# Where the value products of an attention group stand in the matmul stream

### Which function is being tuned?

```python
h = gamma * rmsnorm(x) + beta                      # gamma, beta from the condition
q, k, v = split(h @ W_q.T), split(h @ W_k.T), split(h @ W_v.T)
attn = softmax(scale * einsum('bnqd,bnkd->bnqk', q, k))
o = einsum('bnqk,bnkd->bnqd', attn, v)             # the value product of the change
x = x + alpha * (merge(o) @ W_o.T)
x = x + alpha2 * swiglu(gamma2 * rmsnorm(x) + beta2)
out = (layernorm(x) * weight + bias + shift) * weight + bias
```

### Which lines change?

In a group's schedule, key tile 0 was multiplied in slots 5, 9, 13, 17 and key tile 1 in slots 6, 10, 14, 18. Now both are multiplied in slots 6, 10, 14, 18, tile 0 first. Nothing else changes: the same matmuls, operands and signals.

```diff
-                    if s > GRP and (s - 1) % GRP < TT and has(i):
-                        weighted_values((s - 1) // GRP - 1, (s - 1) % GRP, i, p)
+                    if s > GRP and (s - 1) % GRP == 1 and has(i):
+                        for t in range(TT):
+                            weighted_values((s - 1) // GRP - 1, t, i, p)
                     if not first:
                         dense(s, i, p)
```

### Where does the old version spend its time?

One profiled execution on the slowest core, in us unless ns is written; L12 is line 12 of the kernel. 1 busy time (PEld: TensorE's weight loads), 2 busy tenths in 40 slices (PEclk: granted clock), 3 DMA queues, 4 the chain that ended last, 5 costly groups with the idle time before them and its releaser, 6 DMA issues.

```text
span 718.5 us, 14999 instructions
## 1 busy us (share of the span) xinstructions
PE 676.5 (94%) x5494; PEld 551.6 (77%) x5494; DVE 445.9 (62%) x901; ACT 360.5 (50%) x866; POOL 290.8 (40%) x355
## 2 busy tenths in 40 slices
PE   5569899999999999999999999999999999999994
PEld 4547666666776666666666659999999999999994
DVE  6264476656655765576656634666666676776765
ACT  2305466556655665566556663444444444444431
POOL 7110131323132313231322013667666777776653
PEclk9757799999999999999999999999999999999998
DMA  5794875788678768886687101011111111111110
GB/s 129 149 163 108 104 148 140 132 124 162 142 125 120 154 145 133 122 160 131 114 125 136 25 9 53 1 38 44 50 44 45 38 36 36 36 36 36 37 37 30
DMA packets 63591, 64.66 MB, mean 90 GB/s; under 512 B 6056, under 2 KB 59944, under 8 KB 63560
## 3 DMA queue, kind: packets, MB, share of 16 engines
q1 hardware_dynamic: 63560, 64.25, 46.6%
HBM read 42.60 MB, written 21.04 MB: 89 GB/s over the span
## 4 chain that ended last, share of the span: by engine, by line
PE 72%; DMA 17%; DVE 5%; SPq 4%; issue 1%; ACT 1%; POOL 1%; DVEq 0%; POOLq 0%
PE bank L752 47%; DMA qs<-nmt 12%; PE bank L967 11%; PE bank L982 6%; DMA qk_scratch<-kn 3%; PE bank L815 3%; PE bank L931 3%; SPq L293 3%; PE bank L849 1%; SPq L302 1%; DMA ks<-qk_scratch 1%; PE bank L781 1%; DMA w_stage<-in_attn_w 1%; DVE neg_max L647 1%; PE bank L796 1%
## 5 line engine op out<-in xcount | busy, mean ns | idle before, releaser
L647 DVE TENSOR_REDUCE neg_max<-bank 128x2 f32<-128x512 f32 x256 | 172.9, 688 | 125.1 <-PE bank L931 123.6
L505 ACT ACTIVATE prob<-bank 128x512 f32<-128x512 f32 x256 | 151.3, 600 | 127.9 <-PE bank L967 127.0
L752 PE MATMUL bank<-xn,w_ffn 128*128 128x256 f32 x1536 | 200.5, 280 | 0.0
L752 PEld LDWEIGHTS bank<-xn,w_ffn 128*128 128x128 f32 x1536 | 187.5, 188 | 0.0
L967 PE MATMUL bank<-qs,ks 64*128 64x256 f32 x512 | 121.1, 323 | 13.9 <-DMA qs<-nmt 11.9
L435 POOL TENSOR_TENSOR qs<-prob,qs 128x256 fp32r<-128x256 f32 x128 | 101.5, 793 | 80.1 <-ACT qs L566 78.3
L931 PE MATMUL bank<-ks,qs 48*128 48x256 f32 x512 | 122.5, 331 | 6.1 <-DMA ks<-qk_scratch 3.6
L967 PEld LDWEIGHTS bank<-qs,ks 64*128 64x128 f32 x512 | 78.6, 191 | 57.6 <-issue 37.6
L571 ACT ACTIVATE prob<-bank 128x256 f32<-128x256 f32 x128 | 49.0, 383 | 138.1 <-PE bank L752 138.1
L752 PE MATMUL bank<-w_ffn,qs 128*128 128x256 f32 x768 | 107.4, 278 | 1.2 <-POOL qs L435 1.1
L931 PEld LDWEIGHTS bank<-ks,qs 48*128 48x128 f32 x512 | 78.0, 195 | 29.6 <-issue 12.7
(11 more groups left out here) (77 smaller groups left out, 690.9 us busy)
## 6 DMA issues: line engine op xcount, KB each, us to landing
qs<-qk_scratch SPq DMA_DIRECT2D x96, 128.0 KB, 4.7
ks<-qk_scratch SPq DMA_DIRECT2D x96, 128.0 KB, 6.2
qk_scratch<-qn SPq DMA_DIRECT2D x16, 512.0 KB, 3.1
qk_scratch<-kn SPq DMA_DIRECT2D x16, 512.0 KB, 2.9
crow<-cond_rows SPq DMA_DIRECT2D x16, 384.0 KB, 3.8
x_sb<-in_x SPq DMA_DIRECT2D x16, 256.0 KB, 3.6
out<-v SPq DMA_DIRECT2D x16, 256.0 KB, 2.2
w_stage<-in_ffn_w SPq DMA_DIRECT2D x12, 256.0 KB, 3.6
```

The lines of the kernel that those rows point to most:

```text
L505: sc.activation(prob[:, s % RING, :, :], st[s % 2][:].rearrange("p (t q) -> p t q", t=TT), ACT.Exp, scale=SCALE).then_inc(exp_done[s], 1)
L647: ve.reduce_max(neg_max[:, h // HH, c:c + TT], mx[h % 2][:].rearrange("p (t k) -> p t k", t=TT), AX.X, negate=True).then_inc(max_done[h], 1)
L752: op = te.matmul(out, lhs(l, k), rhs(r, k), start=start and k == 0 and n == 0, stop=stop and k == tiles - 1 and n == 2)
```

### What were the times without the change?

| | before |
|---|---|
| median of 3 runs | 733.54 us (723.63 to 736.23) |
| profiled execution, span | 718.5 us |
| TensorE matmul busy | 676.5 us (94%) |
| VectorE / ScalarE / GpSimd busy | 445.9 / 360.5 / 290.8 us |
| value products (L982), busy | 82.2 us, 1024 instructions |
| chain that ended last, by engine | PE 72%, DMA 17%, DVE 5%, SyncE queue 4% |
| of it, DMA `qs<-nmt` (the maxima) | 12% |
| stretch 110 to 380 us: matmul busy, DMA share | 265.03 of 270 us, 0.76 |

### What was predicted before the run?

Two nearly tied phase 1 loops, TensorE's stream and the keys-store-gathers-maxima path, were taken to bound the kernel. 2.6 us over about 13 steps plus about 1 us in each of the last two gave 4.6 us saved: 729 us, range 717 to 736.

### Did it help?

Slower: a run takes 1.2% more time than it did.

| | before | changed |
|---|---|---|
| median of 22 runs | 731.43 us (720.64 to 736.23) | 739.60 us (729.16 to 751.83) |
| ratio, 95% interval | | 1.0116 (1.0073 to 1.0159) |
| measured again, beside the experiments | 723.57 us (717.16 to 739.72, 13 runs) | 739.78 us (731.23 to 747.03, 4 runs) |
| once more, beside the control run | 728.30 us (716.46 to 742.94, 13 runs) | |
| profiled execution, span and mean granted clock | 718.5 us, 0.962 | 750.0 us, 0.916 |

The changed kernel is slower by 1.2% there, and by 2.4% (1.4% to 3.4%) beside the experiments. All ratios are taken without the slow executions of either kernel, the medians with them. The first profile of the changed kernel fell in its longest execution, so what follows is read from the second one, of 729.3 us, the shortest of its four.

The account below looks back on a forecast made before the run.

Parts of the forecast that it names:

- Two loops nearly tied: Phase 1: TensorE's stream, and a loop from slot 8 through keys, store, six gathers and maxima issue to the next slot 0.
- most of the gain lost behind the gathers: Slots 8 to 13: about 1.0 of 1.2 us gained there is lost, as earlier maxima would queue behind the gathers.
- 1.2 us a step out of TensorE's stream: Phase 1 step of some 23.6 us: the merge saves TensorE 1.2 us; were TensorE the only limit, 16 steps give 19 us.
- six changes of tile shape: Slots 5 and 13 lose one change each, slots 9 and 17 two each, at an estimated 0.20 us per change.
- 0.2 us a step left at the end: Slots 5 and 6, ahead of slot 8: 0.2 us gained in about 13 steps, 2.6 us in all.
- 1 us in each of the last two steps: Last two steps, which gather nothing: about 1 us gained in each, part of the 4.6 us total.
- 1.0 us of TensorE's gain: Gain between slot 8 and the transposed maxima of slot 13, about 1.0 us a step, expected not to reach the end.
- scores held up by the merged block: Strongest slower case: a merged block's 16 instructions delay scores, exp or maxima run dry, 0.3 us a step, about 738 us.

Follow-up runs that it names:

- control run: Kernel before (two blocks) with 8 extra matmuls at the end of slot 19, ahead of the wait for the maxima: 722.76 us, 1.0033 of the kernel before.

### Why was the prediction wrong?

The prediction said 729 us, a small gain, with 717 to 736 us as its range; 739.60 us was measured, a loss of 1.2%.

**The cause.** Merging the two value-product blocks shortened TensorE's stream by 0.79 us a step, but the step's length is set by another path: keys, store, gathers, maxima. TensorE therefore stood idle longer ahead of slot 0, 1.54 us on average in place of 0.50 us, and behind four such waits its granted clock fell from 2.4 to 1.2 GHz for 7 to 10 us. From 92 to 432 us it was low for 30.7 us against 3.4 us before. The experiment that shows it: with 8 needless matmuls put into that wait, and the merged blocks kept, the kernel took 724.41 us in place of 739.78 us, level with the kernel before (723.57 us). With the same 8 matmuls the two-block kernel took 722.76 us, 1.0033 of the kernel before, so what they take off the merged kernel is for the most part what the merge had cost. Between executions that were granted the same clock some 2 to 4 us are left to the merged kernels that nothing here explains.

**Two loops nearly tied, and most of the gain lost behind the gathers: right.** The prediction said that a gain between slots 8 and 13 would leave the maxima standing behind the gathers. The chain of the changed kernel does run through the key store, the six gathers and the maxima, and steps in which the clock stayed up have nearly the old length (23.89 against 23.75 us).

**1.2 us a step out of TensorE's stream: too large.** The prediction counted six changes of tile shape at 0.20 us each. Two blocks of 0.57 us became one of 1.00 us, so each of the four merges gives 0.14, not 0.20 us; with the two places at which the scores now follow scores that makes an estimate of 4 x 0.14 + 2 x 0.20 = 0.96 us. Measured was less: 0.79 us between steps of the two kernels without their waits (23.25 and 22.46 us), and 0.73 us between those with 8 extra matmuls in both, 24.34 us with two blocks and (353.77 - 1.08 - 234.66) / 5 = 23.61 us merged. The Trainium skill, "TensorEngine Tiling (Array Packing)", "Key Properties", says that a change of the tiling mode drains TensorE. The trace agrees in so far as a pair of scores takes 0.43 us behind a block of another tile shape and 0.23 us behind another pair of scores.

**0.2 us a step left at the end, and 1 us in each of the last two steps, 4.6 us in all: not seen.** From the start of slot 0 to the second pair of scores of slot 8 TensorE took 9.74 us in the kernel before (299.21 to 308.95) and 9.74 us in the changed one (329.23 to 338.97). By the end of the value products of slot 6 it was 0.08 us ahead (2.75 in place of 2.83 us from slot 4 on), and it gave that back ahead of slot 8 (0.95 in place of 0.87 us). The last step, from its slot 0 to the last transposes of the attention output, took 40.28 us (402.07 to 442.35) in place of 36.97 us (394.57 to 431.54). Two falls of the clock stand in it, of 6.8 and 3.4 us, and the scores waited 2.6 us for exp in place of 1.7 us.

**The step that failed: a longer wait was taken as free.** The prediction followed 1.0 us of TensorE's gain into the wait for the maxima and priced it at nothing. In its place the runs showed a clock that falls behind such waits, 27.3 us more at 1.2 GHz between 92 and 432 us, and with it 8.2 to 16.2 us lost by the medians instead of 4.6 us gained. The kernel before had the warning in its own trace: behind the wait of 0.45 us at 202 us its clock fell once, and that step took 25.50 us. For the slower side the prediction named scores held up by the merged block, 0.3 us a step, which would give 738 us. That this lies close to the 739.60 us measured is chance: in the steady steps the hold-up came to the 0.08 us just told, and with the wait filled the kernel with the same blocks took 724.41 us.

### What carries over to other kernels?

Before shortening the stream of an engine, ask which path closes the step; if it is another, the gain becomes a wait, and on TensorE a wait can cost the clock, as the 30.7 us at 1.2 GHz here did. Then the loss falls on the matmuls behind the wait, which may well be those on the critical path. Read the granted clock in short stretches behind each wait; if it falls, either shorten the other path, or keep TensorE at work while it waits and take nothing away from it. Before moving a transfer forward in a full queue, look at what then goes out behind it: with the maxima of the first half issued ahead of the gathers, those of the second half came late, and the kernels took 776.71 us (merged) and 798.09 us (two blocks).

### What did the runs show of the hardware?

- Waits as short as 1.33 us (changed kernel) and 0.45 us (kernel before), in a stream otherwise busy throughout, were followed by 10.2 and 3.4 us at 1.2 GHz. The length of the wait does not settle it alone: waits of 1.62 us at 234.03 and 353.32 us were followed by none.
- The clock is a good part of the spread of one kernel's times. With 8 extra matmuls a step in the two-block kernel, and TensorE never idle from 110 to 380 us in the profiled one, ten runs lay within 3.5 us (720.79 to 724.24, clock 0.973 to 0.978); the kernel before beside them ran from 716.46 us at 0.969 to 742.94 us at 0.924.
- A transfer of maxima of 8 KB took 4.7 to 6.4 us to land when it was issued behind six gathers. Behind twelve it took 7.83 us when it went out 1.2 us after the last of them, and 5.77 us when it went out 3.2 us after.
